# Two small weight loads moved to another DMA queue and cast on ScalarE, and GpSimd's waits before the xT load taken out

### Which function is being tuned?

```python
def attn(Z_in, A_l, r_l, B_l, C_l):              # Z_in: (4, 2048, 2048), D = 256
    X = Z_in[:, :D, :]
    Y = Z_in[:, D:, :]
    U = jnp.einsum('ij,bjn->bin', B_l, X)
    W = jnp.einsum('ij,bjn->bin', C_l, X)
    att = jax.nn.relu(jnp.einsum('bdn,bdm->bnm', U, W))
    att = att.at[:, 2047, 2047].set(0.0)
    X_out = X + jnp.einsum('ij,bjm->bim', A_l, jnp.einsum('bdn,bnm->bdm', X, att))
    Y_out = Y + r_l * jnp.einsum('bdn,bnm->bdm', Y, att)
    return jnp.concatenate([X_out, Y_out], axis=1)

def ffn(x, gate_w, up_w, down_w, gate_s, up_s, down_s):   # hidden 2048, inner 5632
    g = (x @ gate_w.T) * gate_s
    u = (x @ up_w.T) * up_s
    return ((silu(g) * u) @ down_w.T) * down_s

x = x + layernorm(attn(layernorm(x), A_l, r_l, B_l, C_l))
x = x + layernorm(ffn(layernorm(x), gate_w, up_w, down_w, gate_s, up_s, down_s))
```

### What was edited?

`blT` and `clT` are loaded as float32 on ScalarE's queue, each in two pieces, into a new tile `blclf`; they stand in that queue ahead of the five small constants. Four ScalarE activations cast them into `bltb` and `cltb`; they stand in ScalarE's order ahead of the activations for the statistics of the top rows. The first matmuls wait for these casts instead of for the DMA. GpSimd no longer waits for its first loads before it issues the load of `xT`, and its wait for `xTb` in a later block is gone as well.

```diff
+    blclf = s0.enter_context(nc.sbuf_tensor("blclf", [P, 2 * JT, J], F32))
...
+    for jt in range(JT):
+        pl.dma("sWB0", "scalar", blclf[:, jt, :],
+               t_blT.ap()[jt * P:(jt + 1) * P, :])
+        pl.dma("sWB0", "scalar", blclf[:, JT + jt, :],
+               t_clT.ap()[jt * P:(jt + 1) * P, :])
+    WB0 = pl.v("sWB0")
     pl.dma("sSM", "scalar", rl_sb[:, :], t_rl.ap())
...
-    pl.dma("sWB0", "gpsimd", bltb[:, :, :],
-           t_blT.ap().rearrange("(jt p) j -> p jt j", p=P))
-    pl.dma("sWB0", "gpsimd", cltb[:, :, :],
-           t_clT.ap().rearrange("(jt p) j -> p jt j", p=P))
-    WB0 = pl.v("sWB0")
...
-    pl.em("gpsimd", fn=None,
-          w=[("sWB0", WB0), ("sXTT", XTT), ("sAMX", AMX)])
     for k in range(4):
         pl.dma("sXTB", "gpsimd", xTb[:, 4 * k:4 * k + 4, :],
...
+    for jt in range(JT):
+        pl.aop(lambda e, jt=jt: e.activation(bltb[:, jt, :], blclf[:, jt, :],
+                                             AF.Copy),
+               w=([("sWB0", WB0)] if jt == 0 else []))
+        pl.aop(lambda e, jt=jt: e.activation(cltb[:, jt, :],
+                                             blclf[:, JT + jt, :], AF.Copy))
+    blcl_cast = pl.v("sAC")
...
-                w = [("sWB0", WB0), ("sDV", xn_done)]
+                w = [("sAC", blcl_cast), ("sDV", xn_done)]
...
     pl.new_block()
-    pl.em("gpsimd", fn=None, w=[("sXTB", XTB)])
     load_chunk(0)
```

### What did one profiled run look like?

The page is one execution under the profiler, slowest core; times in us unless marked ns, Lnnn a source line. Parts: engine busy times, 40 slices in busy tenths (PEclk is TensorE's granted clock), DMA queues, the critical chain, the costliest instruction groups (busy, mean ns, idle before and its releaser), DMA issues.

```text
span 1355.3 us, 12849 instructions; the slowest of 8 cores (1347.5 to 1355.3 us)
## 1 busy us (share of the span) xinstructions
PE 1143.1 (84%) x5236; PEld 505.6 (37%) x5236; DVE 349.1 (26%) x392; ACT 219.2 (16%) x319; POOL 53.7 (4%) x76
## 2 busy tenths in 40 slices
PE   2059889870799999999999999999999999999820
PEld 0014334330444444444444444444444444444310
DVE  2057354358401023010230102301032000321460
ACT  2132333243410000000000000000000000000275
POOL 1000000000000000000000000000000000000011
PEclk9679999995599999999999999999999999999975
DMA  9930000006994331934309433193431934212077
GB/s 280 159 52 1 1 1 0 1 1 252 164 166 71 64 62 18 168 64 68 57 11 164 74 63 62 19 167 65 71 54 24 164 62 78 47 27 37 0 125 124
DMA packets 27593, 104.45 MB, mean 77 GB/s; under 512 B 2320, under 2 KB 4880, under 8 KB 24080
## 3 DMA queue, kind: packets, MB, share of 16 engines
q0 software_dynamic: 23936, 83.63, 38.3%
q1 hardware_dynamic: 2592, 17.86, 3.7%
q10 hardware_dynamic: 1008, 2.15, 0.6%
HBM read 162.09 MB, written 16.78 MB: 132 GB/s over the span
## 4 chain that ended last, share of the span: by engine, by line
PE 66%; DVE 2%; issue 1%; ACT 1%; DMA 1%; POOLq 0%; DVEq 0%; ACTq 0%
PE ps_f L784 23%; PE ps_f L800 22%; PE ps_f L836 21%; DMA y<-w2b 1%; DVE acc L849 1%; DVE hdn L814 1%; ACT w2b L745 0%; ACT w2b L726 0%; DVE acc L721 0%; ACT ngW L742 0%; ACT t3c L734 0%; ACT rW L738 0%; ACT t3c L736 0%; ACT t3c L740 0%; POOLq L77 0%
## 5 line engine op out<-in xcount | busy, mean ns | idle before, releaser
L836 PE MATMUL ps_f<-dwb,hdn 128*128 128x512 bf16 x1408 | 307.2, 380 | 15.9 <-DVE hdn L814 11.8
L784 PE MATMUL ps_f<-lnfT,gw_sb 128*128 128x512 bf16 x1408 | 313.1, 381 | 5.6 <-PEq L77 5.6
L800 PE MATMUL ps_f<-lnfT,uw_sb 128*128 128x512 bf16 x1408 | 311.1, 379 | 0.0
L836 PEld LDWEIGHTS ps_f<-dwb,hdn 128*128 128x128 bf16 x1408 | 137.5, 98 | 185.6 <-issue 22.8
L784 PEld LDWEIGHTS ps_f<-lnfT,gw_sb 128*128 128x128 bf16 x1408 | 138.2, 98 | 173.3 <-issue 8.5
L800 PEld LDWEIGHTS ps_f<-lnfT,uw_sb 128*128 128x128 bf16 x1408 | 137.8, 98 | 166.1
L814 DVE SCALAR_TENSOR_TENSOR hdn<-ps_f,us_sb,sg 128x1024 bf16<-128x1024 f32 x44 | 56.5, 1284 | 555.7 <-PE ps_f L800 555.7
L810 ACT ACTIVATE sg<-ps_f,gs_sb 128x1024 bf16<-128x1024 f32 x44 | 49.1, 1115 | 833.4 <-PE ps_f L784 833.4
L849 DVE TENSOR_TENSOR acc<-acc,ps_f 128x2048 f32<-128x2048 f32 x40 | 91.5, 2287 | 167.5 <-PE ps_f L836 166.9
L435 PE MATMUL ps_t<-att,xTb 128*128 128x512 bf16 x512 | 113.8, 379 | 0.0
L379 PE MATMUL ps_a<-wb,ub 128*128 128x512 bf16 x128 | 38.1, 400 | 55.2 <-PEq L77 41.7
(11 more groups left out here) (105 smaller groups left out, 357.9 us busy)
## 6 DMA issues: line engine op xcount, KB each, us to landing
gw_sb<-gw POOLq DMA_DIRECT2D x22, 1024.0 KB, 9.8
uw_sb<-uw POOLq DMA_DIRECT2D x22, 1024.0 KB, 10.3
dwb<-dw POOLq DMA_DIRECT2D x11, 2048.0 KB, 18.2
xbuf<-x SPq DMA_DIRECT2D x8, 1024.0 KB, 25.1
y<-xbuf SPq DMA_DIRECT2D x8, 1024.0 KB, 4.6
y<-w2b POOLq DMA_DIRECT2D x8, 1024.0 KB, 8.6
xTb<-xT POOLq DMA_DIRECT2D x4, 1024.0 KB, 18.4
xtop_sb<-xtop ACTq DMA_DIRECT2D x1, 1024.0 KB, 6.1
```

Of the source, the lines that this page charges most:

```text
L784: e.matmul(ps_f[:, half, :], gw_sb[:, slot, ht * P:(ht + 1) * P], lnfT[:, ht, half * 512:(half + 1) * 512], start=(ht == 0), stop=(ht == H ...
L800: e.matmul(ps_f[:, 2 + half, :], uw_sb[:, slot, ht * P:(ht + 1) * P], lnfT[:, ht, half * 512:(half + 1) * 512], start=(ht == 0), stop=(ht ...
L836: e.matmul(ps_f[:, bs + hc, :], hdn[:, li, tt * P:(tt + 1) * P], dwb[:, li, hc * 512:(hc + 1) * 512], start=(li == 0), stop=(li == blk - 1)),
```

### How long did it take before?

| what | us |
|---|---|
| time, median of 2 runs (1356.73 to 1357.34) | 1357.03 |
| time of the profiled execution | 1357.16 |
| span of its slowest core, core 1 (all cores: 1347.5 to 1355.3) | 1355.3 |
| TensorE busy with matmuls | 1143.1 (84%) |
| products of `ub` and `wb` on TensorE: first start | 25.43 |
| the four `xTb` loads: issued from, to | 50.4, 52.6 |
| the four `xTb` loads, issue to landing: least, median, most | 9.1, 18.4, 26.4 |
| load of `cltb` on GpSimd's queue, issue to landing | 22.7 |

### What happened to the run time?

Change in run time: -0.24%.

| what | before | after |
|---|---|---|
| time, median | 1356.55 us | 1353.39 us |
| ratio of the times, 95% interval | | 0.9976 (0.9967 to 0.9985) |
| block 1's first matmul, mean of the 8 cores | 80.83 us | 77.36 us |
| the same, earliest and latest core | 78.96, 82.44 us | 76.11, 79.55 us |
| first product of `bltb`, mean of the cores | 26.0 us | 32.3 us |

The ratio is a gain of 3.3 us, with an interval of 2.0 to 4.5 us (1356.55 times 1 minus the ratio). Some executions of every kernel ran with the cores of one die at a lower granted clock and took longer; they count in the medians given here and not in the ratios. The start of block 1 is read from the timeline of each core; on the mean of the cores it came 3.47 us earlier. A profile shows one execution, and in each of these two the cores start block 1 up to 3.5 us apart.

What follows compares the result with a forecast made beforehand. The first block was taken as bound by DMA traffic, what follows by TensorE. Closing the hole moves the block's end from 79.8 to about 75.5 us, the moved loads cost nothing: 1352.8 us, 1349.5 to 1357.0 us in 8 of 10 cases.

Steps and rivals of the forecast that it cites:

- The first block is bound by its DMA traffic: The first block is limited by DMA traffic, not TensorE; attention starts at 79.80 us, 0.8 us after the last `xTb` load lands.
- the hole in the traffic at the wait: DMA engines partly idle from 44 to 52 us, around GpSimd's wait before issuing `xTb`; removing it wins 4.0 to 4.2 us.
- The new path of `blT` and `clT`: In the first block, slower loads move the first matmul from 25.4 to about 31 us; 41 us of slack, no cost.
- The way to a slower kernel: Small loads on ScalarE's queue starve until nearly 75 us; first block ends near 93 us, 1370 us; over 2% slower 0.02.

### Why was the prediction right?

The main cause of the outcome is the removal of GpSimd's wait before it issues the load of `xT`. With the waits taken out and nothing else changed, the kernel ran at 0.9971 (0.9959 to 0.9984) of the kernel before, 1353.9 us against 1357.17 us. With the wait put back into the changed kernel it ran at 1.000 (0.9991 to 1.0009). Three more such waits in the kernel before made it 1.0081 times as long (1.0049 to 1.0113; by four of its five executions 8.5 us) and put off the start of the attention block by 8.8 us. The second wait that the change removes, before the FFN's weights, stands some 250 us behind the landing of `xT` and had nothing to wait for: with only the first wait put back, nothing was left of the gain.

**The first block is bound by its DMA traffic, and its end is the landing of `xT` plus 0.8 us.** Right, and shown: the next block starts 0.76 to 0.86 us behind the last completion update of `xT` on every core, with the wait and without it (the trace has 16 such updates for each load, read here as one from each DMA engine). With the load of `xT` issued in the next block, that block started at 51.7 us instead of 80.8 us, and the kernel ran at 0.9880 (0.9862 to 0.9898) of before. The time that the DMA engines are busy up to the landing (the DMA share, which is the mean busy share of the core's 16 DMA engines, times the length) hardly moves: 74.6 us before, 74.0 us after, 73.4 us with three more waits. The idle time moves: 5.4, 2.6 and 15.4 us, all on the mean of the cores.

**The gain is the hole in the traffic at the wait, 4.0 to 4.2 us.** The mechanism is right; the size is two terms off, and that they nearly cancel is luck. It was read from core 1 alone. Taken as the length times (1 minus the DMA share) in the windows from 44 to 56 us, the hole was 3.6 to 8.0 us on the 8 cores and 5.2 us on the mean, and after the change it was -1.0 us (the share runs a little over 1). That is 6.2 us. Against it stands a term that the prediction did not have: the uneven end. Over the last 10 us before the landing, taken as 0.8 us before the start of the next block, the engines' idle time comes to 0.35 us on the mean before and 3.2 us after. 6.2 less 2.8 is 3.4 us, and the start of the attention block moved by 3.47 us on the mean of the cores; the time moved by 3.3 us (2.0 to 4.5). Counted over the whole stretch up to the landing, it is 2.8 us less idle time and 0.6 us less busy time, so the split into hole and end holds to about half a microsecond.

The wait had made all engines begin `xT` together, and the completion updates show it. The last load ahead of `xT` has 16, and they lay 4.6 us apart before; the first 16 of `xT`, behind the wait, lay 1.0 us apart, and the last 16 again 1.0 us. Without the wait the same three were 7.4, 6.1 and 5.3 us. So the idle time at the old wait was in part an uneven end of its own, and that part moved behind `xT` instead of vanishing. That it belongs to the missing wait is shown: with the waits taken out and the small loads in their old place the last 16 lay 5.9 us apart and the idle time of the last 10 us was 3.7 us; with the loads moved and the wait kept it was 1.1 us and 0.3 us. Which engines run ahead, and why, stays open.

The prediction put the start of the attention block at about 75.5 us, from core 1's 79.8 us. It came at 78.36 us on core 1 and at 77.36 us on the mean.

**The new path of `blT` and `clT` is slower but off the path that sets the end.** Right. The four loads were expected near 25 us and had landed at 26.9 us, the casts with their gaps took 2.0 us against an estimate of 1.6 us (for which the prediction gave no row), and the first matmul of the slowest core was at 32.8 us against the 31 us forecast. In the kernel with the loads moved and the wait kept, that delay of 6 us cost nothing: ratio 1.000 (0.9991 to 1.0009). `wb` is finished 33 us before the next block even so.

**The way to a slower kernel, the small loads starved behind the bulk until nearly 75 us.** It did not happen. They share the engines with the large loads, but behind the four pieces, which had landed at 26.9 us, one landed every 3 to 5 us, the last at 46.4 us.

The total was forecast at 1352.8 us and came to 1353.39 us: 4.2 us off the 1357.03 us that were known then, where 3.3 us were measured. That the gain stays within 2% was plain from the slack: all that the change touches, but for the wait that had nothing to wait for, lies within an interval of 80 us, whose end it could move only by what the DMA engines had been idle.

### What carries over to other kernels?

When a stretch is bound by DMA traffic, look for slices in which the DMA share falls while bytes are still to be moved, and for the issue that waits there: a wait in the issuing engine's program put off the end by about 3 us each time here (3.2 to 3.5 us for the one that the change removes, 2.9 us for each of three added ones), and it is worth removing if nothing needs the order. Take the size of the hole from all cores, and expect part of it back as an uneven end: 5.2 us of hole gave 3.3 us of time. Moving a load to another engine's queue, by itself, changed nothing (1.000). The larger fault here was the block boundary: the end of the first block waited for the load of `xT`, which nothing in that block reads. Such a load is better issued in the block that needs it, which was worth 16.3 us here against 3.3 us for the change.

### What did the runs show of the hardware that was not expected?

- The last 16 completion updates of `xT` lay 0.4 to 1.5 us apart on the 8 cores when its loads had been issued behind a wait, and 3.9 to 6.9 us apart when the queue ran through (idle time of the DMA engines in the last 10 us: 0.35 us against 3.2 us on the mean).
- The end of the first block waited for a load that no instruction of the block reads: block 1 started 0.76 to 0.86 us behind its last update, and at 51.7 us instead of 80.8 us when the load was issued in block 1.
- With `xT` issued in block 1, TensorE's granted clock was 1.00 from 72 to 76 us, with no work left since 71.8 us, and 0.50 when the work came back after 10.8 us; the next 16 products of 128x512 took 5.78 us instead of 3.63 us. An earlier start that ends in a new wait can lose part of its gain that way (the start came 18.8 us earlier, the time fell by 16.3 us, 13.8 to 18.7).
- The five small constants of ScalarE's queue, now behind four loads of 128 KB, landed 25.8 to 39.0 us after their issue, where it was 10.4 to 24.3 us before. Their landings lay 3 to 5 us apart whether a load had 0.5 KB or 22 KB, so here the place in the queue set the time, and not the size.
